# A three-part reordering around the norms of a perceiver-style kernel: a weight split on ScalarE, the end of cross attention, and identity products on TensorE

### Which function is being tuned?

```python
x = x + _L0_xattn_ref(_layernorm(x), ctx, W, b)                 # a product with x, and one with the context's mean
x = x + _L0_attn_ref(_layernorm(x), Wqkv, bqkv, Wo, bo)         # 16 heads, causal band of 128
x = x + _L0_ffn_ref(_layernorm(x), ...)                         # 16 routed experts + 1 shared, silu(x w1) * (x w3), then w2
x = x + _L1_xattn_ref(_layernorm(x), ctx, ctx, Wq, bq, ...)     # cross attention, softmax over the QUERY axis
x = x + _L1_attn_ref(_layernorm(x), w_qkv, b_qkv, w_o, b_o)     # windows of 128, rolled by 64
x = x + _L1_ffn_ref(_layernorm(x), gate_w, ...)                 # 8 experts, top 2, exact gelu, then a layer norm

def _L1_xattn_ref(query, key, value, Wq, bq, Wk, bk, Wv, bv, Wo, bo):
    Q, K, V = _proj(query, Wq, bq), _proj(key, Wk, bk), _proj(value, Wv, bv)
    scores = jnp.einsum('bihd,bjhd->bijh', Q, K) * SCALE
    attn = jax.nn.softmax(scores, axis=1)
    return jnp.einsum('bijh,bjhd->bihd', attn, V).reshape(B, S, D_MODEL) @ Wo + bo
```

### Which lines change?

- ACT: the first split of expert 0 (`split0(0, 0)`) stood ahead of attention 0; it now stands inside it, behind the copies of Q0, K0 and Q1 from PSUM.
- PE: the thirds of the last four V tiles (128 to 131) are made later, by the table `LATE_V`, in chunks 763 to 779 in place of 755 to 777, in some chunks two thirds at once.
- The end of cross attention: DVE copies its half of the mixed output when the first two groups of heads are done; PE starts the output product with that half for both row blocks, and then does the other half. Of the norm after it, DVE takes both blocks' moments first and then both normalisations.
- Attention 1: half of the rolled copy to `XT` goes from DVE to ACT; in both attentions the addition of the output bias to `X` on DVE moves behind the third block of maxima.
- PE: products of the identity with itself, written to PSUM bank 5, which nobody reads: 9 ahead of the first turn of attention 1, 10 between the two turns ahead of each FFN, 2 behind the turns.

```diff
--- before.py
+++ after.py
@@ -29,6 +29,10 @@
 R_L0X, R_L0V, R_L0O, R_XV, R_XO, R_AV, R_AO = range(7)
 BSLOT = [0, 1, 2, 3, 0, 1, 2]
 NPC = 32
+LATE_V = {
+    763: [(128, 0)], 765: [(128, 1)], 767: [(128, 2)], 769: [(129, 0), (129, 1)], 771: [(129, 2)],
+    773: [(130, 0), (130, 1)], 775: [(130, 2)], 777: [(131, 0), (131, 1)], 779: [(131, 2)],
+}
 TURN_BANK = (4, 5, 0, 1)
 TURN_ACT = (0, 1, 9, 11, 13, 15)
 MIX = 4
@@ -108,8 +112,10 @@
 
 def due_v(k):
 
+    if k in LATE_V:
+        return LATE_V[k]
     n = (k + 14) // 6
-    return (n, (k + 14) % 6 // 2) if k % 2 and v_tile(n) < NT else None
+    return [(n, (k + 14) % 6 // 2)] if k % 2 and n < 128 else []
 
 
 def turned_by(u, n):
@@ -422,9 +428,14 @@
         def tensor_program(e):
             w = Waits(e, S)
 
-            def turn_x(u, b=0):
+            def idle_products(n, b):
+                for _ in range(n):
+                    e.matmul(bank(b, 0, 128), ident[:, :], ident[:, :], start=True, stop=True)
+
+            def turn_x(u, b=0, idle=(0, 0)):
                 w.wait_ge("const", 1)
                 for i in range(2):
+                    idle_products(idle[i], 5)
                     w.wait_ge("ln_xn", 2 * u + i + 1)
                     for c in range(NC):
                         m = e.transpose(bank(b + c // 2, 256 * (c % 2) + 128 * i, 128),
@@ -434,9 +445,8 @@
 
             def wait_xt(u):
                 if u != 2 and u != 5:
-                    w.wait_ge("xt_dve", (1, 2, 0, 3, 7)[u])
-                if u != 4:
-                    w.wait_ge("xt_act", (1, 2, 4, 5, 0, 7)[u])
+                    w.wait_ge("xt_dve", (1, 2, 0, 3, 5)[u])
+                w.wait_ge("xt_act", (1, 2, 4, 5, 7, 9)[u])
 
             def early_v(r, parts):
                 q, j = r // 2, 128 * (r % 2)
@@ -479,9 +489,11 @@
 
             def attention(A):
                 u = A.u
-                turn_x(1 + 3 * u)
+                turn_x(1 + 3 * u, 0, (9 * u, 0))
                 if u == 0:
                     early_v(2 * LAST_Q + 1, (2,))
+                else:
+                    idle_products(2, 5)
                 wait_xt(1 + 3 * u)
                 w.wait_ge(A.d_w, 16)
 
@@ -586,7 +598,8 @@
             w.wait_ge("x_mean", 2)
             attention(attn[0])
 
-            turn_x(2, 6)
+            turn_x(2, 6, (0, 10))
+            idle_products(2, 5)
 
             def up0(x, k):
                 r, n = x % 2, 3 * x + k
@@ -699,7 +712,7 @@
             for n in range(2):
                 for part in range(3):
                     project_v(n, part)
-            project_v(*due_v(-1))
+            project_v(2, 0)
             w.wait_ge("k_lo", 8)
             w.wait_ge("d_q", 256)
             for k in range(NCH):
@@ -709,8 +722,8 @@
                     if k:
                         w.wait_ge("kr_out", 4 * (g - 2) + ch)
                     project_k(g, ch)
-                elif due_v(k):
-                    project_v(*due_v(k))
+                for n, part in due_v(k):
+                    project_v(n, part)
                 scores(k, 1)
                 if k % MIX == MIX - 1:
                     for n in range(max(k - MIX - 1, 0), k - 1):
@@ -718,17 +731,21 @@
             mix(NCH - 2)
             mix(NCH - 1)
             w.wait_ge("ot_dve", 1)
+            w.wait_ge("d_wo", 16)
+            for i in range(2):
+                for c in range(2):
+                    e.matmul(bank(2 + i), OT[:, c, 128 * i:128 * i + 128], WO[:, c, :], start=(c == 0), stop=False)
             w.wait_ge("ot_act", 1)
-            w.wait_ge("d_wo", 16)
-            for i in range(2):
-                for c in range(NC):
+            for i in range(2):
+                for c in range(2, NC):
                     m = e.matmul(bank(2 + i), OT[:, c, 128 * i:128 * i + 128], WO[:, c, :],
-                                 start=(c == 0), stop=(c == NC - 1))
+                                 start=False, stop=(c == NC - 1))
                 m.then_inc(S["xo_mm"], 1)
 
             attention(attn[1])
 
-            turn_x(5, 6)
+            turn_x(5, 6, (0, 10))
+            idle_products(2, 5)
 
             def up1(n):
                 pc, f = n // 4, n % 4
@@ -865,8 +882,13 @@
 
                 w.wait_ge("d_bc", 16)
                 w.wait_ge("bq_scaled", 1)
-                for c, qk in ((0, 0), (0, 1), (1, 0), (1, 1), (2, 0)):
+                for c, qk in ((0, 0), (0, 1), (1, 0)):
                     project_out(c, qk)
+                if u == 0:
+                    w.wait_ge("mean_mm", 1)
+                    split0(0, 0)
+                project_out(1, 1)
+                project_out(2, 0)
                 exps(0)
                 project_out(2, 1)
                 project_out(3, 0)
@@ -899,8 +921,6 @@
                 e.activation(HF[:, 0, n % 3, :], bank(n % 3, 0, 256), ACT.Silu).then_inc(S["f0_silu"], 1)
 
             move_xt(1)
-            w.wait_ge("mean_mm", 1)
-            split0(0, 0)
             attention(attn[0])
             w.wait_ge("amix_mm", 4)
             split0(0, 2)
@@ -961,6 +981,10 @@
 
             split1(0, 0)
             split1(0, 1)
+            w.wait_ge("turned", 2 * 4 + 2)
+            d, s, o = XT[:, 2:4, :], bank(1).rearrange("p (c i) -> p c i", c=2), attn[1].roll
+            e.activation(d[:, :, 0:256 - o], s[:, :, o:256], ACT.Copy).then_inc(S["xt_act"], 1)
+            e.activation(d[:, :, 256 - o:256], s[:, :, 0:o], ACT.Copy).then_inc(S["xt_act"], 1)
             attention(attn[1])
             take_xt(5, XS1, "f1_xs")
             w.wait_ge("d_b1", 16)
@@ -988,10 +1012,6 @@
                 w.wait_ge("ln_rstd", 2 * u + i + 1)
                 e.tensor_scalar(xns[u][:, i, :], X[:, i, :], mv[:, i, 0:1], rstd[:, i:i + 1],
                                 ALU.subtract, ALU.mult).then_inc(S["ln_xn"], 1)
-
-            def layernorm(u, i):
-                moments(X, i)
-                normalised(u, i)
 
             def move_xt(u):
                 w.wait_ge("turned", 2 * u + 1)
@@ -1053,17 +1073,13 @@
                 u = A.u
                 if A.roll:
                     n = 256 - A.roll
-                    for b in range(2):
-                        d, s = XT[:, 2 * b:2 * b + 2, :], bank(b).rearrange("p (c i) -> p c i", c=2)
-                        w.wait_ge("turned", 2 * 4 + b + 1)
-                        e.tensor_copy(d[:, :, 0:n], s[:, :, A.roll:256]).then_inc(S["xt_dve"], 1)
-                        e.tensor_copy(d[:, :, n:256], s[:, :, 0:A.roll]).then_inc(S["xt_dve"], 1)
+                    d, s = XT[:, 0:2, :], bank(0).rearrange("p (c i) -> p c i", c=2)
+                    w.wait_ge("turned", 2 * 4 + 1)
+                    e.tensor_copy(d[:, :, 0:n], s[:, :, A.roll:256]).then_inc(S["xt_dve"], 1)
+                    e.tensor_copy(d[:, :, n:256], s[:, :, 0:A.roll]).then_inc(S["xt_dve"], 1)
                 else:
                     move_xt(1)
                     early_out(2 * LAST_Q + 1)
-                w.wait_ge(f"d_bi{BSLOT[A.ro]}", 16 * (u + 1))
-                for i in range(2):
-                    e.tensor_tensor(X[:, i, :], X[:, i, :], BI[:, BSLOT[A.ro], :], ALU.add).then_inc(S["x_abias"], 1)
 
                 def values_out(i):
                     w.wait_ge("av_mm", 2 * u + i + 1)
@@ -1104,6 +1120,9 @@
                 reciprocals(0)
                 maxima(2)
                 reciprocals(1)
+                w.wait_ge(f"d_bi{BSLOT[A.ro]}", 16 * (u + 1))
+                for i in range(2):
+                    e.tensor_tensor(X[:, i, :], X[:, i, :], BI[:, BSLOT[A.ro], :], ALU.add).then_inc(S["x_abias"], 1)
                 values_out(0)
                 maxima(3)
                 reciprocals(2)
@@ -1151,7 +1170,7 @@
                 e.tensor_copy(hi[:, 0], src).then_inc(S[name], 1)
                 w.wait_ge(name, 1)
                 e.tensor_tensor(lo[:, 0], src, hi[:, 0].bitcast(F32), ALU.subtract).then_inc(S[name], 1)
-                w.wait_ge("xt_act", 3 if u == 2 else 6)
+                w.wait_ge("xt_act", 3 if u == 2 else 8)
                 e.tensor_tensor(lo[:, 1], XT[:, 2:4, :], hi[:, 1].bitcast(F32), ALU.subtract).then_inc(S[name], 1)
 
             split_xt(2, XS, "f0_xs")
@@ -1339,22 +1358,25 @@
                     reciprocals(k - 1)
                 if due_k(k):
                     k_raw(*due_k(k))
-                if due_v(k) and due_v(k)[1] == 2:
-                    v_out(due_v(k)[0])
+                for n, part in due_v(k):
+                    if part == 2:
+                        v_out(n)
                 if k in (8, 9):
                     w.wait_ge("d_bi0", 32)
                     e.tensor_tensor(X[:, k - 8, :], X[:, k - 8, :], BI[:, BSLOT[R_XO], :], ALU.add).then_inc(S["x_xbias"], 1)
                 if k % 8 in (2, 3) and k // 8 + 3 < NG:
                     split_hi(k // 8 + 3, (k % 2,))
             reciprocals(NCH - 1)
-            w.wait_ge("mix_mm", NCH)
+            w.wait_ge("mix_mm", NCH - 2)
```

(16 more changed lines are left out.)

### What did one profiled run look like?

One profiled execution on the slowest core, in us unless ns is written; L12 is line 12 of the kernel. 1 busy time (PEld: TensorE's weight loads), 2 busy tenths in 40 slices (PEclk: granted clock), 3 DMA queues, 4 the chain that ended last, 5 costly groups with the idle time before them and its releaser, 6 DMA issues.

```text
span 2636.4 us, 59485 instructions
## 1 busy us (share of the span) xinstructions
PE 2589.4 (98%) x21016; PEld 2189.4 (83%) x21016; DVE 1958.3 (74%) x3862; ACT 1871.4 (71%) x6854; POOL 1276.7 (48%) x2225
## 2 busy tenths in 40 slices
PE   8998999999999999999999999999999998999998
PEld 6876999888888888888888888888888885799997
DVE  8875866578777787777877787777777776655655
ACT  2214444388888888888888888888888886444553
POOL 4433111265566655666556665565655653222222
PEclk9999999999999999999999999999999999999999
DMA  9995443667666666666666666666666653555452
GB/s 387 390 343 213 180 180 144 156 165 177 169 157 168 155 163 167 165 160 157 172 165 162 157 163 166 161 164 165 154 168 164 169 127 120 201 182 188 178 189 72
DMA packets 132443, 473.32 MB, mean 180 GB/s; under 512 B 31144, under 2 KB 31272, under 8 KB 124848
## 3 DMA queue, kind: packets, MB, share of 16 engines
q1 hardware_dynamic: 124896, 456.14, 59.9%
q10 hardware_dynamic: 7248, 13.37, 1.4%
HBM read 244.47 MB, written 17.30 MB: 99 GB/s over the span
## 4 chain that ended last, share of the span: by engine, by line
PE 96%; DVE 1%; DMA 1%; ACT 1%; issue 0%; POOL 0%; SPq 0%; DVEq 0%; POOLq 0%; ACTq 0%
PE PB L644 21%; PE PB L671 15%; PE PB L659 14%; PE PB L679 14%; PE PB L747 7%; PE PB L762 7%; PE PB L455 7%; PE PB L606 6%; PE PB L619 3%; PE PB L496 1%; ACT EE L928 1%; PE PB L553 1%; PE PB L503 1%; DMA WA<-in_l0a 0%; DMA WF<-in_l0f 0%
## 5 line engine op out<-in xcount | busy, mean ns | idle before, releaser
L928 ACT ACTIVATE EE<-PB,small 128x256 f32<-128x256 f32 x3136 | 1442.5, 481 | 205.6 <-DVE small L1299 191.8
L1299 DVE TENSOR_REDUCE small<-PB 128x2 f32<-128x512 f32 x1568 | 1031.8, 683 | 355.5 <-PE PB L671 355.4
L928 ACT ACTIVATION_READ_ACCUMULATOR EE<-PB,small 128x1 f32 x3136 | 663.8, 212 | 0.0
L1563 POOL TENSOR_TENSOR VS<-V,small 128x128 f32<-128x128 f32 x784 | 319.1, 407 | 702.5 <-DVE small L1305 694.5
L644 PE MATMUL PB<-CTX,WKV 128*128 128x256 f32 x4704 | 625.0, 283 | 0.0
L644 PEld LDWEIGHTS PB<-CTX,WKV 128*128 128x128 f32 x4704 | 588.6, 190 | 0.1
L671 PEld LDWEIGHTS PB<-QS,STK 128*128 128x128 f32 x3136 | 469.0, 190 | 125.6 <-issue 82.7
L671 PE MATMUL PB<-QS,STK 128*128 128x256 f32 x3136 | 555.6, 289 | 8.7 <-ACT EE L928 5.8
L659 PE MATMUL PB<-WKV,CTX 128*128 128x512 f32 x1584 | 432.0, 395 | 0.8 <-DVE V L1295 0.8
L679 PE MATMUL PB<-EE,VS 128*32 128x256 f32 x6272 | 379.5, 382 | 1.3 <-POOL VS L1563 1.2
L659 PEld LDWEIGHTS PB<-WKV,CTX 128*128 128x128 f32 x1584 | 273.0, 190 | 36.7 <-DVE V L1295 1.2
(11 more groups left out here) (210 smaller groups left out, 2530.6 us busy)
## 6 DMA issues: line engine op xcount, KB each, us to landing
STK<-KHL SPq DMA_DIRECT2D x1568, 128.0 KB, 2.5
RW<-in_l1f SPq DMA_DIRECT2D x32, 2048.0 KB, 8.0
AR<-in_ctx SPq DMA_DIRECT2D x49, 1024.0 KB, 8.2
RAW<-in_ctx SPq DMA_DIRECT2D x98, 512.0 KB, 3.7
WF<-in_l0f SPq DMA_DIRECT2D x17, 2304.0 KB, 8.6
V<-v_scr SPq DMA_DIRECT2D x64, 256.0 KB, 2.9
v_scr<-RAW ACTq DMA_DIRECT2D x49, 256.0 KB, 7.2
RW<-in_l1a SPq DMA_DIRECT2D x1, 4096.0 KB, 12.7
```

Source lines behind the costliest of these rows:

```text
L928: m = e.activation(EE[:, b, s, :], bank(2 * (k % 2) + half, 256 * (s % 2), 256), ACT.Exp, bias=nm[:, b, s:s + 1], accum_out=su[:, b, s:s + 1])
L1299: e.tensor_reduce(nm[:, k % RING, 2 * half:2 * half + 2], bank(2 * (k % 2) + half).rearrange("p (s i) -> p s i", s=2), axis=AX.X, op=ALU.m ...
L1563: e.tensor_tensor(VS[:, b, :].rearrange("p (s d) -> p s d", s=4), V[:, t % 4, 128 * c:128 * c + 128].rearrange("p (s d) -> p s d", s=4), r ...
```

### What were the times without the change?

| what | value |
|---|---|
| time, median of 3 runs | 2639.12 us (2638.47 to 2639.99) |
| time of the profiled execution | 2638.13 us |
| its span | 2636.4 us |
| PE busy | 2589.4 us, 98% |
| DVE, ACT, POOL busy | 74%, 71%, 48% |

### Faster or slower?

The edit hardly moved the run time (-0.41%).

| kernel | time, median (range) | ratio to the kernel before, 95% interval |
|---|---|---|
| before | 2639.08 us (2638.47 to 2639.99) | |
| changed | 2627.19 us (2626.58 to 2628.24) | 0.9959 (0.9949 to 0.9970) |

The change takes 11.9 us off by the medians, 0.41% by the ratio. The profiled execution of the changed kernel took 2626.74 us, its span is 2625.0 us, 11.4 us less than before. PE's records are busy for 2593.8 us of it (99%), 4.4 us more than before: the work put into the gaps counts as busy.

The account below looks back on a forecast made before the run. PE bounds the kernel (98% busy); only its waits and stretches below full clock can be won. Gains of 6.7, 2.2, 0.9, 0.6 and twice 1.6 us, less 0.5, sum to 13.1 us: 2626.0 us, range 2622.5 to 2631.0.

Parts of the forecast that it names:

- early copies in attention 0: Attention 0: ACT copies before waiting for the first expert's load; second scores near 209.8 instead of 216.51; gain 6.7 us.
- the parts I named: Attention 0, PE from 199.45 without a stop: three projections of 1.83 us, scores of 0.94, two more projections.
- the products give 1.6 us each: Behind the norms at attention 1 and last FFN: identity products keep PE's clock up; 1.6 us gained at each.
- later V thirds: End of cross attention: four V thirds move to earlier-bound chunks' successors' opposite kind; a pair falls from 4.2 to 3.65 us; gain 2.2.
- the output product and moments: End of cross attention and its norm: output product started earlier and moments reordered; gain 0.9 us.
- the shared copy: Norm ahead of attention 1: sharing the rolled copy takes 0.6 us of the 1.29; the 2.68 us gap stays.
- the moved bias addition: Addition of the output bias on DVE, moved later in both attentions: may cost 0.5 us.
- products at half clock: Strongest way to slower: products take 4.6 us in each of three 2.7 us gaps; 2645 us; chance of slower 0.02.

### Why was the prediction right in its sum and wrong in its terms?

The forecast was 2626.0 us, between 2622.5 and 2631.0; the time is 2627.19 us. The sum of 13.1 us against 11.9 measured is made of terms that missed in opposite directions.

**The main cause.** The kernel is faster mainly because PE no longer starts its work behind a norm at its lower clock: with the 35 identity products left out, the changed kernel took 2633.87 us, ratio 0.9984 (0.9975 to 0.9992) against 0.9959 (0.9949 to 0.9970), a loss of 6.6 us. The second cause is that ACT no longer waits for a load ahead of Q0 in attention 0: with the split put back, the ratio was 0.9972 (0.9961 to 0.9984), a loss of 3.4 us, though this interval overlaps the changed kernel's; the split alone, in the kernel before, gave 0.9989 (0.9981 to 0.9998). These two together, without anything else of the change, reached 0.9967 (2628.7 us), most of the gain, so that here too the products are worth more (0.0022, 5.8 us) than the split (2.9 us). That it is the clock shows outside the traces as well: its mean over a run was 0.994 to 0.996 in the eleven runs without the products, and 0.997 to 0.999 in the changed kernel's five. In the two traces of before and after it looks the other way round, 7.2 us in attention 0 and 2.8 behind the norms. There the kernel before kept its clock at the first FFN; the three traced kernels that ran attention 0 at full clock and had no products at that norm lost it.

- *That early copies in attention 0 gain 6.7 us.* The mechanism was right to the line: the second scores came 7.2 us earlier (the parts I named add up to 7.0, not to 6.7). Filling the wait with products, the split left in place, gave 3.0 us at the same point by the clock alone, granted 1.00 in place of 0.50. But as a term of the time it was too large: alone the part won 3.4 us by the medians (ratio 0.9989, 2.9 us), put back it cost 3.4. I took one execution's landing of the load, 205.2 us, for all of them. In the eight traces it lies between 202.6 and 205.2 us, as the load ahead of it lands, and with the split put back three of seven runs were as quick as the changed kernel. And where the split was moved alone, the trace shows 1.1 us given back at the first FFN (72 records in 10.21 us, not 9.06) and 0.9 at the end of cross attention (48 mixes in 5.13 us, not 4.54), both at a clock of 0.50. How much of the missing 3 to 4 us is the load's landing and how much the clock stays open.
- *That the products give 1.6 us each at attention 1 and the last FFN.* In the traces it was 1.7 and 1.1 us; the mechanism held, ten of them fitted into 2.7 us (2.40 us), and nothing waited for them. The term of 3.2 us was mis-sized: leaving them out cost 6.6 us. One place was missed, the first FFN. I read from its 9.06 us (0.126 a record) that the clock does not fall there. In the two kernels whose split was moved and that had no products at this norm it did fall, 10.17 and 10.21 us, and so it did where the split stayed and the wait in attention 0 was filled with products, 10.34 us. Of the 6.6 us the traces show 4.9 at the three norms; 1.9 is a wait for loads that varies by itself from 1.6 to 3.6 us.
- *That later V thirds gain 2.2 us.* They gain 1.0 us ahead of the last K projection, and with the thirds put back the time is 2627.74 us, the same ratio of 0.9959. I priced the chunks that lost a third at the pace of the last ones, 3.65 us a pair, but they still hold K projections: a pair takes 4.1 us there, with waits of 0.25 to 0.52 us for ACT and for DVE's copies of K. Behind them the changed kernel's trace loses 1.1 us, 0.9 of it in the last 48 mixes at a clock of 0.50 (5.16 us). That is not the thirds' doing: with late thirds and the split put back the mixes took 4.25 us, and with early thirds and the split alone 5.13.
- *That the output product and moments gain 0.9 us and the shared copy 0.6.* The output product starts without a wait for the copy (0.81 us before), but its first block is done later, 5.5 us behind its start and not 3.8, and both normalisations now stand at the end of DVE's chain. From the output product to the first projection of attention 1 it takes 12.0 us against 12.2. All of this and the V thirds are the 1 to 2 us that split and products alone lack, and the intervals of those two ratios overlap.
- *That the moved bias addition may cost 0.5 us.* Nothing of it shows: from the first scores of attention 1 to the last FFN it takes 37.7 us before (2261.2 - 2223.5) and 37.8 after (2250.9 - 2213.1).
- *That products at half clock could hold up three gaps.* They ran at 0.12 us a record, at full clock. They start right behind the work before them; that this is why was not tested.

The Trainium skill, in "TensorE: Matmul & The Clock Gate", section "What's actually happening", says that the clock gate has two states only, 1.2 and 2.4 GHz. These traces agree: stretches that lie wholly in one level show 0.50 or 1.00. The same page of the Trainium skill, in "HAM oscillation — how this bites in real kernels", describes matmul work that starts on the lower level after each wait for a load. Attention 0 of the kernel before agrees: 8 records in 3.78 us behind a wait of 4.06 us, and 1.89 us with the wait filled. Shorter waits for a load went either way: behind waits of 1.6 and 1.7 us for the stacked Q, the first 12 records of a K projection took 2.70 us in the changed kernel and 1.60 us in the one with the V thirds put back.

### What carries over to other kernels?

Look behind each wait of the busiest engine, not only at it: compare the pace of the first records with that of the same shape elsewhere. Here waits of about 2.7 us cost another 1 to 2 us each in the records that follow, in 11 of the 12 such waits of the four traces that left them empty, and work nobody reads, sized to end before the wait does, takes that back. Do not read the worth of removing a wait for a load from one trace: the same load landed up to 2.6 us apart in eight executions, and the part that looked worth 7 us gave about 3.

### What did the hardware show that I had not expected?

- The same gap, in the same program place, was followed by a low clock in some traces and not in others. Ahead of the first FFN, with the same waits of 2.7 and 0.8 us, the kernel before ran its 72 records in 9.06 us, and the kernel with the split alone in 10.21 us.
- One more place loses to the clock, and nothing in the change touches it: the first scores of cross attention, behind the wait for the stacked Q. In seven of the eight traces the clock fell to 0.50 there. In the eighth, with the V thirds put back, it did not, and the first mix came 1.5 us earlier than in the changed kernel although the first scores started at the same time (495.3 us).
- Behind short waits in a row the clock can fall as well. Scores of two records of 0.50 us with waits of 0.4 to 0.7 us between them ended in mixes at 0.50 of the clock in the changed kernel. The kernel before has such a row too, with waits of 0.4 to 0.5 us, and its mixes ran at 1.00.
- Two loads in a row carry their spread along. The attention weights, issued between 182.5 and 183.0 us in all eight traces, let the next load of 2304 KB start anywhere from 192.4 to 195.1 us; that one took 9.5 to 10.4 us more.
